# The first adjacency tile requested from GpSimd's queue, with the engines' opening lists reordered

**Trace summary.** How to read it: one execution, slowest core, us unless ns; L and a number is a source line. 1 busy time by engine, 2 the same in 40 slices (tenths; PEclk the granted TensorE clock), 3 DMA queues, 4 the chain that set the end, 5 groups by cost and what they waited for, 6 DMA issues and landing times.

```text
span 145.5 us, 2541 instructions; the slowest of 8 cores (145.0 to 145.5 us)
## 1 busy us (share of the span) xinstructions
PE 138.0 (95%) x657; PEld 115.9 (80%) x657; DVE 108.5 (75%) x231; ACT 77.0 (53%) x140; POOL 28.9 (20%) x50
## 2 busy tenths in 40 slices
PE   4889999999999999999999999999999999999970
PEld 4677989888888888888888888888888888888960
DVE  1898999799997996949479685387771895446882
ACT  3395267656766644934339453396434673144550
POOL 2415209756470050000500005000050000000000
PEclk9999999999999999999999999999999999999999
DMA  4999204920040021110211102111012110030004
GB/s 100 233 265 312 104 5 53 124 41 0 27 106 20 0 74 53 53 41 0 81 54 45 38 9 70 47 54 45 0 36 76 39 52 18 0 144 0 7 0 144
DMA packets 9746, 9.36 MB, mean 64 GB/s; under 512 B 2306, under 2 KB 6916, under 8 KB 9732
## 3 DMA queue, kind: packets, MB, share of 16 engines
q1 hardware_dynamic: 8528, 7.62, 18.5%
q0 software_dynamic: 1200, 1.57, 6.0%
q10 hardware_dynamic: 4, 0.00, 0.0%
HBM read 4.46 MB, written 1.05 MB: 38 GB/s over the span
## 4 chain that ended last, share of the span: by engine, by line
PE 91%; DMA 4%; issue 1%; DVE 1%; SPq 1%; DVEq 0%; ACT 0%; ACTq 0%
PE ps_a L347 26%; PE ps_z L357 8%; PE ps_z L356 8%; PE ps_z L358 8%; PE ps_v L356 7%; PE ps_v L357 7%; PE ps_v L358 7%; PE ps_r L347 4%; PE ps_r L357 4%; PE ps_r L356 4%; DMA staging<-adj_t 4%; PE ps_r L358 4%; PE ps_z L371 2%; PE ps_v L371 2%; PE ps_z L384 1%
## 5 line engine op out<-in xcount | busy, mean ns | idle before, releaser
L327 POOL DMA_DIRECT2D staging<-staging x16 | 7.9, 498 | 58.5 <-DVE staging L793 58.5
L581 ACT ACTIVATE a_hi<-ps_a 128x512 fp32r<-128x512 f32 x14 | 8.3, 596 | 18.1 <-PE ps_a L347 18.1
L757 DVE TENSOR_TENSOR a_lo<-ps_a,a_hi 128x512 fp32r<-128x512 f32 x14 | 9.4, 687 | 8.9 <-ACT a_hi L581 8.9
L347 PE MATMUL ps_a<-adj_hi,nat_hi 128*128 128x512 f32 x56 | 15.6, 391 | 0.1
L347 PE MATMUL ps_a<-adj_lo,nat_hi 128*128 128x512 f32 x56 | 15.4, 391 | 0.0
L347 PE MATMUL ps_a<-adj_hi,nat_lo 128*128 128x512 f32 x56 | 15.3, 389 | 0.0
L618 ACT ACTIVATE r<-r,gate_bias 128x512 f32<-128x512 f32 x12 | 8.4, 724 | 11.8 <-DVE r L821 11.8
L821 DVE TENSOR_TENSOR r<-ps_r,hu 128x512 f32<-128x512 f32 x12 | 8.1, 687 | 8.1 <-PE ps_r L358 8.1
L844 DVE TENSOR_TENSOR v<-v,z 128x512 f32<-128x512 f32 x10 | 6.9, 694 | 8.4 <-ACT v L644 8.4
L644 ACT ACTIVATE v<-ps_v,gate_bias 128x512 f32<-128x512 f32 x10 | 6.9, 688 | 10.5 <-PE ps_v L358 10.5
L347 PEld LDWEIGHTS ps_a<-adj_hi,nat_hi 128*128 128x128 f32 x56 | 10.4, 188 | 2.5 <-issue 0.5
(11 more groups left out here) (117 smaller groups left out, 337.8 us busy)
## 6 DMA issues: line engine op xcount, KB each, us to landing
staging<-staging SPq DMA_DIRECT2D x48, 32.0 KB, 1.9
outs<-xs SPq DMA_DIRECT2D x40, 32.0 KB, 1.9
xs<-x SPq DMA_DIRECT2D x4, 256.0 KB, 5.3
staging<-adj_t SPq DMA_DIRECT2D x4, 256.0 KB, 6.2
w_sum<-gate_weights SPq DMA_DIRECT2D x3, 256.0 KB, 9.0
w_sum<-gate_weights POOLq DMA_DIRECT2D x3, 256.0 KB, 5.3
w_sum<-u_weights SPq DMA_DIRECT2D x2, 256.0 KB, 8.6
staging<-staging POOLq DMA_DIRECT2D x16, 32.0 KB, 1.7
```

The source lines that it names most:

```text
L327: pool.dma_start(landed_square(e, (e + 2) % G), state_square(e, (e + 2) % G)).then_inc(opposite_moved[c], 16)
L347: return pe.matmul(mix_bank[q][j][:], rows[s][:, k, tile(j)], columns[:, k, :], start=start, stop=stop, skip_group_check=True)
L581: act.activation(to, sums, ACT.Copy).then_inc(a_hi_ready, 1)
L757: dve.tensor_tensor(to, sums, high.bitcast(F32), ALU.subtract).then_inc(a_lo_ready, 1)
```

**Old kernel.**

| what | value |
|---|---|
| three timed runs | 147.47, 151.49, 166.45 us; median 151.49 |
| the profiled execution's own time | 147.01 us |
| its span (first to last instruction, slowest core) | 145.5 us; cores 145.0 to 145.5 |
| busy share | PE 95%, DVE 75%, ACT 53%, POOL 20% |
| mean granted TensorE clock of the cores | 0.992 to 1.000 |

**Reference program.**

```python
# x: (16, 512, 256), adj: (512, 512), all float32
h = relu(layernorm(x))                                   # over the last axis
x = x + einsum('nm,bmd->bnd', adj, h) @ weight + bias
h = relu(layernorm(x))
g = h
for _ in range(3):                                       # gated graph steps, in_mat = out_mat = adj
    a = einsum('nm,bmd->bnd', adj, g); av = concat([a, a], -1)
    z = sigmoid(av @ w3.T + b3 + g @ u3.T + bu3)
    r = sigmoid(av @ w4.T + b4 + g @ u3.T + bu3)
    v = tanh(av @ w5.T + b5 + (r * g) @ u5.T + bu5)
    g = (1 - z) * g + z * v
return x + g
```

**Modification.** SyncE no longer asks for adjacency tile 0 (its third request); GpSimd asks for it after the identity. TensorE's four bridging turns wait for the first `rstd` instead of that tile. For tile 0 all three passes run at once, and the high-low passes of tiles 1 to 3 come at the end. ScalarE splits adjacency tile 0 ahead of the first normalised tile, and tile 2 ahead of the second half of x. VectorE computes the statistics of the second half, then the first adjacency remainder, then the first `nat_lo`, and only then variance and centring of the second half.

```diff
@@ sync
-            for k in range(T):
+            for k in range(1, T):
                 load_adj(k)
@@ gpsimd
                                pattern=[[-1, P]], channel_multiplier=1).then_inc(ident_ready, 1)
+            pool.dma_start(adj_raw[:, 0, :], adj_t[0]).then_inc(adj_loaded[0], 16)
@@ tensor
-            pe.wait_ge(adj_loaded[0], 16)
+            pe.wait_ge(rstd_ready, 1)
             for _ in range(BRIDGING_TURNS):
                 pe.transpose(ps_r[0][:, 0:P], ident[:], ident[:])
...
             for k in range(T - 1):
-                for i in (HIHI, LOHI):
+                for i in (HIHI, HILO, LOHI) if k == 0 else (HIHI, LOHI):
                     for j in range(J):
                         first_mix(k, i, j)
-                for j in range(J if k < HALF else 0):
-                    first_mix(k, HILO, j)
             for j in range(J):
                 for i in (HIHI, LOHI):
                     first_mix(T - 1, i, j)
-                for k in range(HALF, T):
+                for k in range(1, T):
                     mm = first_mix(k, HILO, j)
                 mm.then_inc(adj_done, 1)
@@ scalar
-            norm_first(0, 0, range(1))
             split_adj(0)
-            norm_first(0, 0, range(1, HALF))
+            norm_first(0, 0)
             split_adj(1)
+            split_adj(2)
             norm_first(0, 1)
-            split_adj(2)
             split_adj(3)
@@ vector
-            for b in range(J):
-                norm_stats(0, b)
-                norm_var(0, b)
-                norm_eps(0, b)
-                center(0, b * HALF)
-                center(0, b * HALF + 1)
+            norm_stats(0, 0)
+            norm_var(0, 0)
+            norm_eps(0, 0)
+            center(0, 0)
+            center(0, 1)
+            norm_stats(0, 1)
+            adj_rest(0)
             center_rest(0, 0)
-            adj_rest(0)
+            norm_var(0, 1)
+            norm_eps(0, 1)
             center_rest(0, 1)
+            center(0, 2)
+            center(0, 3)
             adj_rest(1)
             center_rest(0, 2)
             center_rest(0, 3)
```

More of the change, by code:

```diff
@@ L560, in split_weight, with norm_first @@
                 act.activation(w_hi[:, w], w_sum[:, w], ACT.Copy).then_inc(w_hi_ready[w], 1)
-            def norm_first(k, b, tiles=range(HALF)):
+            def norm_first(k, b):
                 act.wait_ge(rstd_ready, J * k + b + 1)
-                for t in (b * HALF + i for i in tiles):
+                for t in range(b * HALF, (b + 1) * HALF):
                     act.wait_ge(xn_ready, T * k + t + 1)
```

**After the run.** Change in run time: +2.1%.

The changed kernel is slower: 150.45 us in the median of six timed runs (149.27 to 152.56) against 147.42 of the kernel before; the ratio is 1.021, 95% interval 1.017 to 1.026. So it is slower clear of the noise, but whether by more than 2% is open. A few executions of every kernel take several per cent longer, the 151.49 and 166.45 us of the kernel before among them; the medians count them and the ratios do not. The forecast was 147.0 us.

The account below looks back on a forecast made before the run. The prediction took TensorE to bound the kernel, waiting at the front for the first adjacency tile. The product ending 0.3 us sooner gave 147.0 minus 0.3, with scatter about 147.0 us, range 146.2 to 150.8.

Parts of the forecast that it names:

- the median 5.3 us of GpSimd's other requests: Adjacency tile 0's landing: GpSimd's own 256 KB requests land in 5.3 us, SyncE's adjacency tiles in 6.2; from 1.76, near 7.1.
- a rival: Front, strongest way to slower: shared DMA engines land the tile at 7.5, VectorE's list stands 1.6 us; 148.0 us. Slower over 2%: 0.04.
- likeliest case: Adjacency tile 0's landing: with only half of x ahead of it, 6.3 us, about 1.1 sooner than before.
- the rest is TensorE's own work and moves with it: After the first product: the remaining work shifts with the product's end, 0.3 us sooner, giving 147.0.
- VectorE would wait in the middle of its list: First product: VectorE waits for the tile, the fourth remainder still comes at 12.1 to 12.4, the product ends near 13.7.
- the prediction had 1.1: Front: the first normalised tile stands behind the tile's split; tile lands likeliest at 6.3, TensorE starts near 7.4, 0.9 sooner.
- One reading: First product before the change: TensorE first uses VectorE's fourth remainder six matmuls before 14.01, near 12.6.
- The prediction's ceiling: Front: at the most part of TensorE's wait for the first adjacency tile can go, about one microsecond of 147.

**Why the prediction was wrong.**

The prediction was 147.0 us, no change; measured were 150.45 against 147.42, ratio 1.021. That 150.45 lies below the top of the forecast's range, 150.8, is luck: the top was taken from the scatter of three times of the kernel before, and no step of the sum leads there. The main cause is the move of the request: with it alone, and every list as before, the kernel took 150.61 us (ratio 1.020). With the new lists alone it took 148.78 (ratio 1.005). These ratios are to the kernel before as run beside them, median 147.80. Three costs make up the loss.

- **When the tile lands.** The prediction took the median 5.3 us of GpSimd's other requests, counted from 1.76, and put the landing at 5.7 to 7.1 us, likeliest 6.3, sooner than the 7.42 before. This is the step that failed. The request goes out at 2.02, and the tile lands at 8.54 on core 0, at 7.6 to 8.7 on seven cores, and at 11.4 on core 5. It named the shared DMA engines only as a rival, with a landing at 7.5. Its likeliest case had only half of the first x, 0.26 MB, ahead of the tile; on core 0 SyncE's queue had moved 0.48 MB before 4 us, and the tile's first packets moved between 4 and 5. Third in SyncE's queue it had only the first graph's x ahead of it; in a second queue it shares the DMA engines with all that SyncE asks for, the weights too. With SyncE silent until the tile was there, it landed by 5.4 to 6.7 us on every core. From ScalarE's queue it came as late as from GpSimd's. The 5.3 us came from requests at 22 us and later, when SyncE's loads had been over since 17 us.
- **TensorE's clock.** The prediction said that the rest is TensorE's own work and moves with it. On most cores it does; but the time is that of the slowest of eight. With the request alone moved, two of eight cores, with waits of 1.73 and 2.17 us, fell from 2.4 to 1.2 GHz (granted clock 0.50) for 3 to 4 us. On the worse of them 1.6 us of clock came on top of 0.76 us of lateness. With sixteen turns of the identity ahead of the wait, that kernel took 148.41 us (ratio 1.003) instead of 150.61: the clock was worth about 1.5% of the time there. The Trainium skill, page "TensorE: Matmul & The Clock Gate", section "What's actually happening", says that throttled is the resting state and activity lifts it; the granted clock here agrees in that it fell to 0.50 only in or right behind a wait, but some waits as long left it at 1.00. At the very start the row reads 1.00, yet TensorE's first 17 turns of the identity took 3.75 us on core 0 of the kernel before, 0.22 each, and the sixteen turns that were put ahead of the wait took 1.91, 0.12 each, which fits a throttled start.
- **The lists.** The prediction saw that VectorE would wait in the middle of its list, and that a late tile would then delay the variance and centring of the second half. That mechanism was right and too small: it priced a tile at 7.5 us at 15 for the end of the product and 148.0 for the kernel. With the tile at 8.54 VectorE waited 2.42 us, GpSimd's second inverse deviation came at 11.01, TensorE waited for the second half of x, and the product ended at 16.51 instead of 14.01. Of these 2.5 us, 1.12 are the landing, 0.54 the longer way from landing to the first matmul (1.40 against 0.86, where the prediction had 1.1, since the first normalised tile now stands behind the split), and 0.84 the product itself, 6.57 against 5.73. By the last of the graph steps 2.4 remain, and the core's span is 2.0 longer. One reading was off by one: in the kernel before TensorE first uses the fourth remainder five matmuls before the product's end, near 12.7, and not six; in the new order it is six, so the forecast does not change.

The parts do not add, for they share time. The lists alone cost 0.5% and the request alone 2.0%, together 2.1%: in the changed kernel the product is held up by the second half of x, which goes through VectorE, GpSimd and ScalarE, and takes 6.4 us at full clock (to the start of the projection), 7.1 to 7.2 on the three cores that lost it, so half clock adds 0.7 to 0.8 us, where with the old lists it adds 1.6. That fits the 20 more turns in the changed kernel, which kept the clock on all eight cores of the profiled execution, yet left the time at 150.23 us (ratio 1.015, not clearly apart from 1.021).

In short: about 2 us are on every core, by the late tile and the lists that wait for it; about 1 more is the slowest core's, by a still later tile, a lost clock, or both. How the last microsecond divides between those two was not isolated; with the 20 more turns the slowest core still took 149.7 us at full clock, by its late tile alone. The prediction's ceiling, a microsecond to be won, was never reached since the wait it wanted to shorten grew. Why one core's tile can be two to three microseconds later than the others' stays open.

**What to carry to other kernels.**

A request moved to another queue keeps no place in line: it shares the DMA engines with everything the first queue has in flight, and each core draws its own landing. Price it by a transfer with the same neighbours on the latest of all cores, and read the granted clock behind TensorE's wait core by core, where a few cheap turns of the identity can be worth more than the transfer: with the request alone moved they took the ratio from 1.020 to 1.003, with the new lists too their gain was not clear of the noise. In no engine's list should work that does not need the transfer stand behind it.

**What the runs showed of the hardware.**

- The tile's landing followed its last small packets, not its bytes. On core 5 the tile's bytes were moved by about 7 us, and the last packet of almost no bytes came between 11 and 12. On core 0 the bytes were moved by about 7 too, the last small packet came between 8 and 9, and the landing was at 8.54.
- A wait's length alone did not decide the clock. In the changed kernel it held on core 0 after a wait of 2.31 us and fell on core 1 after 2.11. With the request on ScalarE's queue it held on core 5 after 1.65 and fell on core 2 after 1.58.
- Half the clock lasts on when the work is back: with the request alone, core 6 had 0.50 until past 13 us, though its matmuls ran from 10.04.
- In three of the experiments' profiles (the lists alone, the request alone, SyncE silent) cores 2 and 3 had 0.81 of the clock from about 44 to 49 us, amid steady matmuls, and in two (the request alone, ScalarE's queue) from about 103 to 107. Its cause was not looked for; a fifth less clock over some 5 us is about 1 us on those two cores each time, and no part of the front. With the lists alone it falls on core 2, the slowest of that profile. It was not taken out of any ratio.
